# A graph network on one core: first sum pass over fewer positions, last pass reordered, edge pass stores on SyncE, loop bodies at block beginnings

## The chip, the cores and the metric

One core of a Trainium2 chip runs the whole kernel. The metric is the device time in microseconds. A core has TensorE (PE), VectorE (DVE), ScalarE (ACT), GpSimd (POOL) and SyncE (SP). SyncE and ScalarE issue plain DMAs, each on a queue of its own (q1 and q10 in the profile); GpSimd issues gathers and scatters by index on q0. Each engine runs its own list of instructions in order, and semaphores tie the lists together.

## The reference

x has 100000 rows of 64 channels; src and dst are 50000 edges, sorted by dst.

```
tgt, nbr = src, dst                       # edge_index = [src, dst]
h   = relu([x[tgt], x[nbr] - x[tgt]] @ W + b)
x   = layernorm(x + max(segment_max(h, tgt), 0))
deg = segment_sum(1, dst);  D = deg ** -0.5 (0 where deg is 0)
coeffs = softmax(W2 @ relu(W1 @ [mean of x by channel, mean, std, N, E] + b1) + b2)
result = coeffs[0] * x;  tx = x
for k in 1..5:
    tx = segment_sum(D[src] * D[dst] * tx[dst], src)
    result = result + coeffs[k] * tx
x   = layernorm(x + result)
```

## The kernel before

`build` calls, in this order: `count_and_place` (counts the edges of each node by one-hot matmuls, finds a position for each edge so that the edges of one source stand together, and writes edge records), `edge_pass`, `mixing` (the six coefficients), four times `sum_pass` (H5, H4, H3, H2) and `last_pass`. The polynomial is summed from the highest power down: each sum pass gathers, for each position, the rows of its dst node, weighs them, adds them up along the positions of one source with a scan, and writes them back to a table. Rows of 64 channels lie in `x1` (the normalised rows) and in two tables `tab[0]`, `tab[1]` with two columns of 64: the sum of the far rows, made once in the edge pass, and the running H.

Positions are ordered in three classes: sources that later powers need, sources that only the last sum needs, and the rest. `k.rounds` holds, found at run time, how many rounds of 1024 positions cover the first class (9 here) and the first two (25 here). H4, H3 and H2 run 9 rounds, H5 runs 25. The last pass has a main part of 25 rounds, with gather and scatter, and a tail of 24 rounds, with scatter alone.

In a sum pass a round is four groups of 256 positions. GpSimd issues two gathers a group, VectorE weighs and scans, TensorE turns the tile and turns it back, SyncE stores. Beside that, and without any tie to it, ScalarE makes the output of the 100000 nodes in 100 chunks (`chunks`, eight ACTIVATEs each, L1535, two loads and two stores on its own queue): H5 does 52 of them, the others 16 each.

The edge pass (L978 to L1328) runs 100 groups of 512 positions. A step s of it is written by `turns` as a list of (lag, function): the function is called for group s - lag. SyncE's `load` brings the records (`rows`, `behind`) and a chunk of x; it waits for `far_ready` of the group four before. VectorE's `ids` casts the ids that GpSimd's `gather` (four DMAs for nd, four for pair) needs. ScalarE's list is source, far, turned, pair_turned, give_sums, deviation, make_rows, and it issues the stores of the sums (to both tables) and of the rows (to x1) itself. TensorE's list is product, turn_back, turn, combine, sum_chunk, sum_rows. Four buffers (`NS`) hold four groups.

The last pass has the lists of L1837 (VectorE), L1749 (ScalarE) and L1721 (GpSimd: gather at lag 0, scatter at lag 4), by `staggered`, which works like `turns`.

All loops are `eng.Fori`: one engine, a body with its own counter and a branch back.

## Time and profile before

| | |
|---|---|
| time, median of 3 runs | 3960.89 us (3957.17 to 3962.97) |
| the profiled execution | 3958.88 us, its span 3957.1 us |
| busy in the span | PE 2071.7 us, DVE 2812.9 us, ACT 1992.6 us, POOL 2530.8 us |
| edge pass | 1413 to 2440 us |
| H5; H4, H3, H2 | 2482 to 2747 us; 102 us each |
| last pass | 3056 to 3957 us |

Names: `at_M` is tile `at` of the edge pass (suffix M), H of a sum pass, L of the last pass. "L1225" is a line of the kernel. "[1.04 <-ACT res_L L1744]" behind an instruction: its engine was idle 1.04 us before it, and ScalarE's instruction at line 1744 ended that; "<-issue" means that no other engine ended it. ACTq and SPq are instructions by which the engine issues DMAs; "x2" merges two of them, from the start of the first to the end of the last.

### The profile page before, as it was taken

The page shows a single profiled execution, that of the slowest core. Times are in us where ns is not written, and L with a number is a line of the kernel's source. Part 1 is how long each engine was busy: PE and PEld are TensorE (multiplying, and loading weights), DVE is VectorE, ACT ScalarE, POOL GpSimd, SP SyncE. Part 2 cuts the span into 40 slices and gives each one's busy share as a digit, 9 for nine tenths or more (in the row PEclk, how much of TensorE's full clock was granted, in tenths as well). Part 3 has the DMA queues.
Part 4 walks back from the last instruction along what each step waited for, and adds up shares of the span by engine and source line. Part 5 has one row for each costly group of instructions (what it writes and reads, how often), then busy time and mean ns, then how long its engine had stood idle before and what let it go on. Part 6 is the DMA issues. An engine that isn't in the chain of part 4 may idle for free. (4 is left out here: it accounts for less than half of the span.)

```text
span 3957.1 us, 70841 instructions
## 1 busy us (share of the span) xinstructions
PE 2071.7 (52%) x10111; PEld 1254.2 (32%) x10111; DVE 2812.9 (71%) x12909; ACT 1992.6 (50%) x4945; POOL 2530.8 (64%) x2627
## 2 busy tenths in 40 slices
PE   7996554777777756687677774343333111111000
PEld 5774442444444424454443342111111000000000
DVE  8999999888887757877877787444555555555443
ACT  7998884565665635555555453455443212212332
POOL 5666662555555567777777774676666666776555
PEclk9999997999999968867867776555555555555555
DMA  3213442555555545555555553787555222222221
GB/s 112 91 23 85 106 106 62 160 160 164 167 159 163 158 109 119 118 113 119 119 114 117 119 118 65 180 203 186 150 150 139 55 54 55 54 54 58 60 54 42
DMA packets 775244, 439.41 MB, mean 111 GB/s; under 512 B 546657, under 2 KB 654120, under 8 KB 775085
## 3 DMA queue, kind: packets, MB, share of 16 engines
q1 hardware_dynamic: 505364, 237.54, 23.1%
q0 software_dynamic: 82944, 84.52, 10.6%
q10 hardware_dynamic: 186902, 117.03, 10.2%
q14 instruction: 29, 0.24, 0.0%
q8 instruction: 5, 0.08, 0.0%
HBM read 261.53 MB, written 179.97 MB: 112 GB/s over the span
## 5 line engine op out<-in xcount | busy, mean ns | idle before, releaser
L937 POOL DMA_INDIRECT rec<-rec_sb,pos x392 | 389.0, 992 | 326.3 <-issue 314.8
L1715 POOL DMA_INDIRECT out_x<-res_L,to_L x392 | 388.6, 991 | 240.9 <-ACT res_L L1744 135.3
L1078 POOL DMA_INDIRECT nd_M<-nd,at_M x400 | 396.2, 990 | 143.4 <-issue 122.5
L1083 POOL DMA_INDIRECT pair_M<-x_ext,at_M x400 | 378.1, 945 | 122.0 <-issue 122.0
L855 PE MATMUL gps<-table,hiT 125*128 125x400 bf16 x1568 | 335.0, 362 | 180.2 <-DVE picked L789 179.1
L1535 ACT ACTIVATE node_H<-node_H,mean,M2n 125x64 f32<-125x64 f32 x800 | 275.9, 427 | 282.7 <-issue 204.4
L1105 PE MATMUL back_M<-ident,sums_M 128*128 128x128 f32 x784 | 235.5, 394 | 178.1 <-issue 178.1
L1601 PE MATMUL zT_H<-ident,z_H 128*64 128x128 f32 x416 | 126.3, 407 | 318.7 <-issue 234.9
L766 DVE SCALAR_TENSOR_TENSOR eq<-srcbc,recs,mask 128x128 bf16<-128x128 f32 (+3 forms) x392 | 196.0, 554 | 136.5 <-DMA srcbc<-src_rows 136.4
L1738 ACT ACTIVATE std_L<-M_L,coef 128x2 f32<-128x2 f32 x196 | 56.8, 290 | 457.8 <-DVE M_L L1828 457.6
L1855 PE MATMUL zT_L<-ident,z_L 128*64 128x128 f32 x200 | 60.7, 407 | 417.6 <-issue 312.1
L1514 POOL DMA_INDIRECT rows_H<-tab,at_H x216 | 204.9, 949 | 102.6 <-issue 58.4
L376 POOL DMA_INDIRECT rows_x<-in_x,at_x x196 | 187.6, 957 | 119.7 <-issue 66.0
L537 POOL DMA_INDIRECT rows_y<-in_x,at_y x196 | 186.7, 953 | 120.5 <-ACT edge_x L564 67.4
L855 PEld LDWEIGHTS gps<-table,hiT 125*128 125x128 bf16 x1568 | 156.8, 105 | 331.8 <-DVE picked L789 213.1
L1514 POOL DMA_INDIRECT rows_H<-x,at_H x200 | 189.3, 946 | 110.5 <-issue 59.2
L873 ACT ACTIVATE dist<-hibc,part 125x512 f32<-125x512 f32 x196 | 130.7, 714 | 254.6 <-DMA srcbc<-src_rows 254.5
L1197 ACT ACTIVATE row_M<-u_M,shift_M,rstd_M 128x64 f32<-128x64 f32 x392 | 140.6, 429 | 224.6 <-DVE shift_M L1316 224.6
L1105 PEld LDWEIGHTS back_M<-ident,sums_M 128*128 128x128 f32 x784 | 165.2, 260 | 267.1 <-issue 267.1
L1705 POOL DMA_INDIRECT rows_L<-tab,at_L x200 | 194.9, 975 | 77.3 <-issue 64.5
L597 PE MATMUL aps<-ohc_f,ohp_f 128*125 128x400 bf16 x784 | 155.8, 342 | 126.5 <-DVE ohp_f L508 126.5
L361 DVE TENSOR_SCALAR ohc<-iota,lo 128x400 bf16<-128x400 f16 x784 | 221.3, 323 | 0.0
(301 smaller groups left out, 7143.1 us busy)
## 6 DMA issues: line engine op xcount, KB each, us to landing
tab<-far_sum_M ACTq DMA_DIRECT2D x196, 256.0 KB
hibc_f<-dst_hi_rows SPq DMA_DIRECT2D x98, 256.0 KB
hibc<-hi_rows SPq DMA_DIRECT2D x98, 256.0 KB, 3.4
srcbc<-src_rows SPq DMA_DIRECT2D x98, 256.0 KB, 4.5
x_ext<-wide SPq DMA_DIRECT2D x100, 231.0 KB
wide<-in_x SPq DMA_DIRECT2D x100, 224.0 KB
chunk_M<-in_x SPq DMA_DIRECT2D x100, 224.0 KB
node_H<-in_x ACTq DMA_DIRECT2D x100, 224.0 KB
```

The source lines that it names most:

```text
L361: last = dve.tensor_scalar(ohc[:, u, j, w], k.iota[:], lo[:, w, t], None, ALU.is_equal)
L376: pool.indirect_dma_start(out=rows_x[:, s, j, :], out_offset=None, in_=d.x, in_offset=bass.IndirectOffsetOnAxis(ap=at[:, s, j:j + 1], axis=0),
L766: last = dve.scalar_tensor_tensor(eq[:, j, 0:n], srcbc[:, s, 0:n], recs[:, t, 1], mask[:, GPOS - n:GPOS], ALU.is_equal, ALU.mult, accum_ou ...
L855: last = pe.matmul(gps[j][:, 0:NR], hiT[:, s, h, j * P:(j + 1) * P], table[:, s, w, h], start=h + w == 0, stop=h + w == 2)
L937: pool.indirect_dma_start(out=d.rec, out_offset=bass.IndirectOffsetOnAxis(ap=pos[:, s, j:j + 1], axis=0), in_=rec[:, s, j, :], in_offset=N ...
L1078: pool.indirect_dma_start(out=nd[:, s, j, :], out_offset=None, in_=d.nd, in_offset=bass.IndirectOffsetOnAxis(ap=at[:, s, j, 0:1], axis=0), ...
L1083: pool.indirect_dma_start(out=pair[:, s, j, C:C + EXT], out_offset=None, in_=d.x_ext, in_offset=bass.IndirectOffsetOnAxis(ap=at[:, s, j, 1 ...
L1105: pe.matmul(back[s % 2][:, j, :], sums[:, s, j * P:(j + 1) * P], k.ident[:], start=True, stop=True)
L1514: pool.indirect_dma_start(out=rows[:, s, j, :], out_offset=None, in_=gather, in_offset=bass.IndirectOffsetOnAxis(ap=at[:, s, j:j + 1], axi ...
L1535: last = act.activation(node[:, s, j], node[:, s, j], ACT.Identity, scale=k.M2n[:, col], bias=k.mean2[:, col])
L1705: pool.indirect_dma_start(out=rows[:, s, j, :], out_offset=None, in_=d.tab[1], in_offset=bass.IndirectOffsetOnAxis(ap=at[:, s, j:j + 1], a ...
L1715: pool.indirect_dma_start(out=d.out, out_offset=bass.IndirectOffsetOnAxis(ap=to[:, s, j:j + 1], axis=0), in_=res[:, s, j, :], in_offset=No ...
```

## The change

- **Sum passes.** H5 runs over the first class only (the round count of the other passes). `x1` is gone. `tab[1]` has three columns (far sum, H, normalised row), and a new table `own` has two (far sum, row). H5 gathers from `own`. The chunks of idle nodes are dealt 24, 24, 24 and 28 instead of 52, 16, 16 and 16.
- **Last pass.** It gathers all three columns of `tab[1]`. ScalarE weighs the row part (`near_part`, two ACTIVATEs a group), VectorE adds it (`add_near`), in the place of what H5 did for the second class. `own` and `row` come in one DMA. VectorE's running_sum goes behind moments. On ScalarE target stands between deviation and result; in the tail all deviations go before all targets.
- **Edge pass.** The stores go from ScalarE to SyncE, in a function `give` at lag 3: three columns to tab[1], two to tab[0], and two single columns to `own`. make_rows goes from lag 2 to lag 3 and stands before deviation. The flags `ends` are written by VectorE straight into k.ends, and ScalarE copies them to `ends` for TensorE; VectorE loses the copy and a wait.
- **Loops.** Every loop that was `eng.Fori` is `repeat(eng, ...)`: with a prefetch hint for the branch back in each turn, and with the body's first instruction at slot 0 of an instruction block.
- The memsets and zero fills follow the new widths.

The diff, cut: the replacements of `eng.Fori` by `repeat` in the other loops, the zero fills, renamed semaphores and the `i * 32` that becomes `i * 16` are left out.

```diff
--- before.py
+++ after.py
@@ -114,6 +114,11 @@
         eng.lower_val(v)
     eng.wait_ge(k.begun, 1)
     return values
+
+def repeat(eng, start, end):
+
+    return eng.bass.Fori(start, end, engines=(eng.engine,), hint_back_edge=True, head_slot={eng.engine: 0})
 
 def node_dma(eng, sem, dst, src):
...
@@ -137,8 +142,9 @@
     d.x_ext = dram("x_ext", [N + 1, EXT], FP32)
     d.nd = dram("nd", [N + 1, 4], FP32)
 
-    d.x1 = dram("x1", [NPOS + P, C], FP32)
-    d.tab = [dram(f"tab{t}", [NPOS + P, 2 * C], FP32) for t in range(2)]
+
+    d.tab = [dram("tab0", [NPOS + P, 2 * C], FP32), dram("tab1", [NPOS + P, 3 * C], FP32)]
+    d.own = dram("own", [NPOS + P, 2 * C], FP32)
     with ExitStack() as keep:
         def sb(name, shape, dt=FP32):
             return keep.enter_context(nc.sbuf_tensor(name, shape, dt))
...
@@ -162,10 +168,10 @@
             with nc.psum_tensor("sums", [KN, BANK], FP32) as k.sums_ps:
                 edge_pass(nc, d, k)
                 mixing(nc, d, k)
-            sum_pass(nc, d, k, "H5", 5, gather=d.x1, chunks=(0, 52))
-            sum_pass(nc, d, k, "H4", 4, gather=d.tab[0], store=d.tab[1][:, C:2 * C], chunks=(52, 68))
-            sum_pass(nc, d, k, "H3", 3, gather=d.tab[1], store=d.tab[0][:, C:2 * C], chunks=(68, 84))
-            sum_pass(nc, d, k, "H2", 2, gather=d.tab[0], store=d.tab[1][:, C:2 * C], chunks=(84, NCH))
+            sum_pass(nc, d, k, "H5", 5, gather=d.own, chunks=(0, 24))
+            sum_pass(nc, d, k, "H4", 4, gather=d.tab[0], store=d.tab[1][:, C:2 * C], chunks=(24, 48))
+            sum_pass(nc, d, k, "H3", 3, gather=d.tab[1], store=d.tab[0][:, C:2 * C], chunks=(48, 72))
+            sum_pass(nc, d, k, "H2", 2, gather=d.tab[0], store=d.tab[1][:, C:2 * C], chunks=(72, NCH))
             last_pass(nc, d, k)
 
...
@@ -1064,9 +1069,20 @@
                 sp.wait_ge(chunk_summed[s], before)
                 node_dma(sp, chunk_in[s], lambda a, b: chunk[a:b, s], lambda a, b: by_column[a:b, columns(i, s), :])
 
-            with sp.Fori(0, NI) as i:
-                for s in range(NS):
-                    load(i, s)
+            def give(i, s):
+                again, = settle(sp, k, i + 1)
+                sp.wait_ge(far_back[s], again)
+                sp.wait_ge(row_ready[s], again)
+                sp.dma_start(records(d.tab[1], i, s), given[:, s]).then_inc(row_away[s], 16)
+                sp.dma_start(records(d.tab[0], i, s), given[:, s, :, 0:2 * C]).then_inc(row_away[s], 16)
+                sp.dma_start(records(d.own[:, 0:C], i, s), far_sum[:, s]).then_inc(row_away[s], 16)
+                sp.dma_start(records(d.own[:, C:2 * C], i, s), row[:, s]).then_inc(row_away[s], 16)
+
+            turns(sp, NI - 1, NS, (0, load), (3, give))
+            give(NI - 1, 1)
+            for s in range(NS):
+                groups = NI if s < 2 else NI - 1
+                sp.wait_ge(row_away[s], groups * 64)
 
         @block.gpsimd
         def _(pool):
...
@@ -1177,11 +1193,8 @@
 
             def give_sums(i, s):
                 act.wait_ge(u_done[s], i + 1)
-                act.wait_ge(sum_away[s], i * 32)
-                act.activation(far_sum[:, s, :, 0:C], back[s % 2][:, :, 0:C], ACT.Copy).then_inc(far_back[s], 1)
-                act.wait_ge(far_back[s], i + 1)
-                for t in d.tab:
-                    act.dma_start(records(t, i, s), far_sum[:, s]).then_inc(sum_away[s], 16)
+                act.wait_ge(row_away[s], i * 64)
+                act.activation(far_sum[:, s], back[s % 2][:, :, 0:C], ACT.Copy).then_inc(far_back[s], 1)
 
             def deviation(i, s):
                 act.wait_ge(M2_done[s], i + 1)
@@ -1192,28 +1205,23 @@
                 n, b = two_on(i, s)
                 act.wait_ge(shift_done[b], n + 1)
                 act.wait_ge(row_summed[s], i)
-                act.wait_ge(row_away[s], i * 16)
+                act.activation(ends[:, s], k.ends[:, tiles(i, s)], ACT.Copy)
                 for j in range(GT):
                     last = act.activation(row[:, s, j], u[:, s, j], ACT.Identity, scale=rstd[:, b, GT + j:GT + j + 1],
                                           bias=shift[:, b, GT + j:GT + j + 1])
                 last.then_inc(row_ready[s], 1)
-                act.wait_ge(row_ready[s], i + 1)
-                act.dma_start(records(d.x1, i, s), row[:, s]).then_inc(row_away[s], 16)
 
             act.wait_ge(begun, 1)
-            turns(act, NI - 1, NS, (1, source), (1, far), (0, turned), (1, pair_turned), (2, give_sums), (0, deviation),
-                  (2, make_rows))
-            for s in range(NS):
-                groups = NI if s < 2 else NI - 1
-                act.wait_ge(sum_away[s], groups * 32)
-                act.wait_ge(row_away[s], groups * 16)
+            turns(act, NI - 1, NS, (1, source), (1, far), (0, turned), (1, pair_turned), (2, give_sums), (3, make_rows),
+                  (0, deviation))
+            make_rows(NI - 1, 1)
 
         @block.vector
         def _(dve):
             dve.memset(srcs[:, NS - 1, GPOS:], -2.0)
             dve.memset(sums[:, NS - 1, GPOS - 1:GPOS], 0.0)
             dve.memset(st[:], 0.0)
-            dve.memset(far_sum[:, :, :, C:2 * C], 0.0)
+            dve.memset(given[:, :, :, C:2 * C], 0.0)
             dve.memset(pairT[0:C], 0.0)
             dve.memset(xT[C:EXT + 1, :, :], 1.0).then_inc(begun, 1)
             dve.memset(zero[:], 0.0).then_inc(zeroed, 1)
...
@@ -1462,9 +1468,10 @@
 
+
     NS = 4
     first = coef == 5
-    width = C if first else 2 * C
+    width = gather.shape[1]
     with ExitStack() as scope:
         def sb(nm, shape, dt=FP32):
             return scope.enter_context(nc.sbuf_tensor(f"{nm}_{name}", shape, dt))
@@ -1495,17 +1502,15 @@
         block = scope.enter_context(nc.Block())
 
         def rounds(eng):
-            column = 2 if first else 0
-            return eng.value_load(k.rounds[0:1, column:column + 1], min_val=2, max_val=ROUNDS)
+            return eng.value_load(k.rounds[0:1, 0:1], min_val=2, max_val=ROUNDS)
 
         def rounds_more(eng):
-            column = 3 if first else 1
-            return eng.value_load(k.rounds[0:1, column:column + 1], min_val=1, max_val=ROUNDS - 1)
+            return eng.value_load(k.rounds[0:1, 1:2], min_val=1, max_val=ROUNDS - 1)
 
         @block.gpsimd
         def _(pool):
             n = rounds(pool)
-            with pool.Fori(0, n) as i:
+            with repeat(pool, 0, n) as i:
                 for s in range(NS):
                     again, before = settle(pool, k, i + 1, i)
                     pool.wait_ge(at_ready[s], again)
@@ -1562,11 +1567,11 @@
                 dve.wait_ge(zT_done[s], i)
                 if first:
                     dve.wait_ge(gathered[s], i * (HT * 16) + HT * 16)
-                    of, weight = rows, k.nd[:, position_tiles(i, s), 0]
+                    of, weight = rows[:, s, :, C:2 * C], k.nd[:, position_tiles(i, s), 0]
                 else:
                     dve.wait_ge(value_ready[s], i + 1)
-                    of, weight = value, k.nd[:, position_tiles(i, s), 3]
-                dve.tensor_tensor(z[:, s], of[:, s], bc(weight, C), ALU.mult).then_inc(z_ready[s], 1)
+                    of, weight = value[:, s], k.nd[:, position_tiles(i, s), 3]
+                dve.tensor_tensor(z[:, s], of, bc(weight, C), ALU.mult).then_inc(z_ready[s], 1)
 
             def running_sum(i, s):
                 prev = (s - 1) % NS
...
+        near = sb("near", [P, NS, HT, C])
+        weighed = sb("weighed", [P, NS, HT, C])
+        Dk = sb("Dk", [P, NT])
         value, z = sb("value", [P, NS, HT, C]), sb("z", [P, NS, HT, C])
         sums = sb("sums", [C, NS, HPOS])
         ahead, y, res = sb("ahead", [P, NS, HT, C]), sb("y", [P, NS, HT, C]), sb("res", [P, NS, HT, C])
@@ -1664,6 +1675,7 @@
         zT, backT = ps("zT", [C, BANK]), ps("backT", [P, BANK])
         at_ready, gathered, value_ready, z_ready, zT_done = slots("at_ready", "gathered", "value_ready", "z_ready", "zT_done")
         scanned, backT_done, own_in, ahead_ready = slots("scanned", "backT_done", "own_in", "ahead_ready")
+        near_ready, weighed_ready = slots("near_ready", "weighed_ready")
         y_done, small, M2_done, std_done, shift_done = slots("y_done", "small", "M2_done", "std_done", "shift_done")
         to_ready, res_ready, away = slots("to_ready", "res_ready", "away")
         blank = sem("blank_L")
...
@@ -1684,14 +1696,13 @@
             def load(i, s):
                 before, = settle(sp, k, i)
                 sp.wait_ge(y_done[s], before)
-                sp.dma_start(own[:, s], position_rows(d.tab[0][:, 0:C], i, s)).then_inc(own_in[s], 16)
-                sp.dma_start(row[:, s], position_rows(d.x1, i, s)).then_inc(own_in[s], 16)
+                sp.dma_start(both_own[:, s], position_rows(d.own, i, s)).then_inc(own_in[s], 16)
 
             n, end = rounds(sp), rounds_end(sp)
-            with sp.Fori(0, n) as i:
+            with repeat(sp, 0, n) as i:
                 for s in range(NS):
                     load(i, s)
-            with sp.Fori(n, end) as i:
+            with repeat(sp, n, end) as i:
                 for s in range(NS):
                     load(i, s)
 
...
@@ -1731,6 +1742,14 @@
             def target(i, s):
                 act.wait_ge(away[s], i * (HT * 16))
                 act.activation(to[:, s], k.to[:, position_tiles(i, s)], ACT.Copy).then_inc(to_ready[s], 1)
+
+            def near_part(i, s):
+                act.wait_ge(gathered[s], i * (HT * 16) + HT * 16)
+                act.wait_ge(z_ready[s], i)
+                for j in range(HT):
+                    last = act.activation(near[:, s, j], rows[:, s, j, 2 * C:3 * C], ACT.Copy,
+                                          scale=Dk[:, ds(i * (NS * HT) + (s * HT + j), 1)])
+                last.then_inc(near_ready[s], 1)
 
             def deviation(i, s):
                 act.wait_ge(M2_done[s], i + 1)
...
@@ -1746,12 +1765,13 @@
                 last.then_inc(res_ready[s], 1)
 
             more, n, end = rounds_more(act), rounds(act), rounds_end(act)
-            staggered(act, more, NS, (0, target), (0, deviation), (1, result))
-            with act.Fori(n, end) as i:
+            act.wait_ge(blank, 3)
+            staggered(act, more, NS, (1, near_part), (3, deviation), (4, target), (4, result))
+            with repeat(act, n, end) as i:
+                for s in range(NS):
+                    deviation(i, s)
                 for s in range(NS):
                     target(i, s)
-                    deviation(i, s)
-                for s in range(NS):
                     result(i, s)
 
         @block.vector
...
@@ -1776,8 +1797,13 @@
             def weigh(i, s):
                 dve.wait_ge(zT_done[s], i)
                 dve.wait_ge(value_ready[s], i + 1)
-                dve.tensor_tensor(z[:, s], value[:, s], bc(k.nd[:, position_tiles(i, s), 3], C), ALU.mult
-                                  ).then_inc(z_ready[s], 1)
+                dve.tensor_tensor(weighed[:, s], value[:, s], bc(k.nd[:, position_tiles(i, s), 3], C), ALU.mult
+                                  ).then_inc(weighed_ready[s], 1)
+
+            def add_near(i, s):
+                dve.wait_ge(near_ready[s], i + 1)
+                dve.wait_ge(weighed_ready[s], i + 1)
+                dve.tensor_tensor(z[:, s], weighed[:, s], near[:, s], ALU.add).then_inc(z_ready[s], 1)
 
             def running_sum(i, s):
                 prev = (s - 1) % NS
...
@@ -1834,9 +1860,9 @@
                 dve.scalar_tensor_tensor(shift[:, s], total[:, s], -0.5, rstd[:, s], ALU.mult, ALU.mult
                                          ).then_inc(shift_done[s], 1)
 
-            staggered(dve, more, NS, (0, fetch), (1, mix), (3, add_ahead), (1, weigh), (3, whole_with_ahead), (2, running_sum),
-                      (3, moments), (3, spread), (4, shifts))
-            with dve.Fori(n, end) as i:
+            staggered(dve, more, NS, (0, fetch), (1, mix), (3, add_ahead), (1, weigh), (3, whole_with_ahead), (1, add_near),
+                      (3, moments), (2, running_sum), (3, spread), (4, shifts))
+            with repeat(dve, n, end) as i:
                 for s in range(NS):
                     whole_without(i, s)
                     moments(i, s)
```

## Rows read from the trace of the kernel before

**Rows 1.** The page: the span.
```profile
span 3957.1 us, 70841 instructions
```

**Rows 2.** Stages: length, busy us and instructions per engine, TensorE clock, DMA share, GB/s.
```profile
1413.00:2440.00 1027.00, 742.15 (x2957) 433.18 (x2958) 811.27 (x4086) 519.96 (x1383) 774.23 (x800) 0.76 0.52 115
...
2482.00:2747.00 265.00, 105.25 (x400) 46.94 (x400) 126.12 (x401) 143.41 (x416) 189.29 (x200) 0.50 0.83 199
2750.00:2852.00 102.00, 37.87 (x144) 16.89 (x144) 59.19 (x184) 44.22 (x128) 68.26 (x72) 0.50 0.57 150
3056.00:3625.00 569.00, 105.13 (x400) 46.85 (x400) 313.90 (x1599) 112.53 (x396) 391.60 (x395) 0.50 0.23 55
3625.00:3957.00 332.00, 0.00 (x0) 0.00 (x0) 147.56 (x1059) 103.89 (x389) 191.97 (x198) 0.50 0.22 54
```

**Rows 3.** Timeline, edge pass: start, length, engine, line, tiles, idle before and releaser.
```profile
1916.12 0.16 DVE L1225 CAST at_M<-rows_M 128x8 uint32<-128x8 f32 x1
1916.16 1.43 ACT L1197 ACTIVATE row_M<-u_M,shift_M,rstd_M 128x64 f32<-128x64 f32 x4 [2.62 <-DVE shift_M L1316]
...
1916.42 0.15 DVE L1236 TENSOR_TENSOR far_b_M<-shift_M,nd_M 128x4 f32<-128x4 f32 x1
...
1918.23 0.94 POOL L1078 DMA_INDIRECT nd_M<-nd,at_M  x1 [0.30 <-issue]
...
1918.85 1.42 ACT L1164 ACTIVATE pair_M<-rows_M,far_b_M,far_a_M 128x64 f32<-128x64 f32 x4
...
1920.50 0.40 SPq L1059 DMA_DIRECT2D rows_M<-rec  x1
...
1921.11 0.39 SPq L1062 DMA_DIRECT2D behind_M<-rec  x1
...
1921.76 0.38 ACT L1181 ACTIVATE far_sum_M<-back_M 128x256 f32<-128x256 f32 x1
...
1926.26 0.16 DVE L1225 CAST at_M<-rows_M 128x8 uint32<-128x8 f32 x1
...
1928.37 0.95 POOL L1078 DMA_INDIRECT nd_M<-nd,at_M  x1 [0.30 <-issue]
```

**Rows 4.** Timeline of ScalarE in the first of the three equal passes.
```profile
2787.01 2.76 ACT L1535 ACTIVATE node_H<-node_H,mean,M2n 125x64 f32<-125x64 f32 x8 [2.30 <-issue]
...
2802.18 2.76 ACT L1535 ACTIVATE node_H<-node_H,mean,M2n 125x64 f32<-125x64 f32 x8 [2.48 <-issue]
```

**Rows 5.** Timeline of ScalarE where that pass gives way to the next.
```profile
2853.76 2.43 ACT L1535 ACTIVATE node_H<-node_H,mean,M2n 125x64 f32<-125x64 f32 x7 [26.56 <-DMA node_H<-in_x]
```

**Rows 6.** Timeline of the last pass, main part.
```profile
3211.55 1.01 POOL L1715 DMA_INDIRECT out_x<-res_L,to_L  x1 [1.04 <-ACT res_L L1744]
...
3212.66 0.29 DVE L1779 TENSOR_TENSOR z_L<-value_L,nd_rec 128x128 f32<-128x128 f32 x1
...
3223.01 1.00 POOL L1715 DMA_INDIRECT out_x<-res_L,to_L  x1 [1.05 <-ACT res_L L1744]
```

**Rows 7.** DMA issues of the whole span: count, KB each, median us to landing.
```profile
hibc<-hi_rows SPq DMA_DIRECT2D x98, 256.0 KB, 3.4
srcbc<-src_rows SPq DMA_DIRECT2D x98, 256.0 KB, 4.5
...
x<-row_M ACTq DMA_DIRECT2D x98, 128.0 KB, 2.2
```

**Rows 8.** DMA queues from 1500 to 2400 us: packets, MB, share of 16 engines.
```profile
q10 hardware_dynamic: 139904, 57.82, 23.5%
q1 hardware_dynamic: 106480, 34.80, 18.7%
q0 software_dynamic: 22605, 12.70, 10.0%
```

**Rows 9.** Timeline of the last pass, tail.
```profile
3712.10 0.28 ACT L1738 ACTIVATE std_L<-M_L,coef 128x2 f32<-128x2 f32 x1
...
3713.92 0.97 POOL L1715 DMA_INDIRECT out_x<-res_L,to_L  x1 [3.21 <-ACT res_L L1744]
```

75 lines of the change are left out of this document (37 added, 38 removed).

## The prediction

> **What bounds the kernel now.** I read the stages first, because a share over the whole span mixes eleven blocks with different limits. [rows 1] has the span, 3957.1 us; the profiled execution is 3958.88 us and the median of the runs 3960.89, so 1.8 us lie around the span and the median is 2.0 us above the profiled one. I predict from 3958.9 and add 2 at the end. [rows 2] cuts the span: the edge pass from 1413 to 2440, the first sum pass (H5) from 2482 to 2747, one of the three equal sum passes behind it (102 us), and the last pass in its main part (569 us) and its tail (332 us). The three stages ahead of 1413 are changed in their loop heads only.
>
> In the edge pass the reader should look at GpSimd [rows 3]. Eight gathers make a group of 512 positions; one group begins at 1918.23 and the next at 1928.37, and what stands before both is 0.30 us of "issue": no engine releases them, the gathers run back to back, 10.14 us a group. VectorE has the same pace: the ids of one group are cast at 1916.12 and those of the next at 1926.26. GpSimd starts on a group 2.1 us after its ids are there (1916.12 to 1918.23). So GpSimd sets the pace, and the others have 2.1 us in hand.
>
> In H5 and the passes behind it two engines are near the pace. GpSimd issues 8 gathers a round, 200 in the 265 us of H5 and 72 in the 102 us of a pass behind it [rows 2]: 0.95 us each (189.29 / 200) and 0.30 between, 10 us a round. ScalarE makes the "idle" nodes in chunks: [rows 4] has the first ACTIVATE of chunks at 2787.01 and 2802.18 with two between them, 15.17 / 3 = 5.06 us a chunk: 2.76 us of ACTIVATEs and 2.3 us in which it issues four DMAs. At the end of the first of the three equal passes ScalarE sits idle for 26.56 us [rows 5], its 16 chunks done, while GpSimd's 9 rounds run out.
>
> In the main part of the last pass GpSimd's two scatters and two gathers per group take 5.2 us; two groups take 3223.01 - 3211.55 = 11.46 us, and the wait that is left is a wait for ScalarE's result, 1.04 us [rows 6].
>
> **The change part by part. 1. The shorter first pass and the chunks.** H5 runs 9 rounds instead of 25, the count of the other passes (200 gathers against 72). By GpSimd alone that takes 16 x 10.3 = 165 us away. But the 52 chunks of H5 don't go away: they are dealt 24, 24, 24 and 28 over four passes. A pass that must make 24 chunks holds ScalarE for the present 16-chunk time plus 8 x 5.06 us. Now the next pass begins 26.56 us after the last chunk's ACTIVATEs; of these about 6.5 us would remain in any case (the stores are issued and land, some 3 us with the 2.2 of a like store in [rows 7], then the barrier and the first load, which I put at 3.5). So 20 us of the 40.5 are free, and a pass of 24 chunks takes 102 + 40.5 - 20 = 122.5 us, one of 28 takes 142.7. Sum of the four: 3 x 122.5 + 142.7 = 510, against 265 + 3 + 3 x 102 = 574 now. **-62 us**, not -165: ScalarE is late next. The wider gather (512 B a row instead of 256) is what the other passes do already. Bounds: -50 (contention) to -75.
>
> **2. The edge pass.** It now writes 768 + 512 + 256 + 256 bytes a position instead of 512 + 512 + 256, that is 896 KB a group for 640. The stores move from ScalarE's queue to SyncE's, four a group, and `make_rows` goes from lag 2 to lag 3. ScalarE loses three issues (1.5 us) and its wait for the shift; GpSimd, which is the pace, gets nothing from that. ScalarE gets one small copy (about 0.2 us) and VectorE loses one (0.15): hidden, both have slack.
>
> What costs is the place on SyncE. The order there becomes load(n), give(n-3), load(n+1), and give(n-3) waits for row_ready(n-3). ScalarE makes these rows in its step n, behind `turned(n)`, which needs load(n). So behind the waiting instruction stands the load of the very next group, for which VectorE (ids) and TensorE (turn) wait, and then GpSimd. Before, the load issued at 1920.50 [rows 3] was set free by the far rows of 1918.85: a load ran three groups ahead. Now there is a loop of one step, and I add it up from ids(n), with [rows 3]:
> - ids at 1916.12, the factors of the far rows are done at 1916.42 + 0.15: 0.45 us. ScalarE's work from the far rows (1918.85) to the end of the sums' copy (1921.76 + 0.38) is 3.29 us, through TensorE's two turns, and can now start at once, since the rows of 1916.16 no longer stand ahead. Then the copy 0.2 and the rows 1.43 (same length as at 1916.16). Together 5.4 us, and 0.15 until SyncE issues its first store.
> - The queue. A 128 KB store lands 2.2 us after its issue [rows 7]. [rows 8] gives the time that the transfers take of 16 engines: q10, the very stores that move, 23.5% of 900 us for 57.82 MB, 3.66 us per MB; q1, 4.8 us per MB. So 1.7 us of the 2.2 are fixed. The four stores (0.917 MB) take 3.36 us and the two loads (0.139 MB) 0.67; with GpSimd's queue (q0) taking 10.0% of the engines beside them, 4.4 us. Landing: 5.55 + 1.7 + 4.4 = 11.65, and 0.1 to the next ids.
>
> **T = 11.8 us a group against 10.14**, and GpSimd's 2.1 us in hand don't help, since the loop is closed and the delay comes again with each group. 100 groups, of which 96 pay: 96 x 1.66 = **+159 us**. Bounds: below, if loads and stores did not stand behind each other in the queue, only SyncE's issues count (pitch 0.6 us between 1920.50 and 1921.11; four stores 2.2 us) and then the load alone, 2.2 + 0.6: 5.55 + 2.2 + 2.8 + 0.1 = 10.65, +49 us. And if the 5.4 us were shorter too, 10.2: nothing. Above, the price of hibc and srcbc [rows 7]: two 256 KB transfers on SyncE's queue, issued half a microsecond apart, land after 3.4 and 4.5 us, so the second needs 1.6 us more, 160 KB per us: 1032 KB then take 6.4 us, T = 13.8, +350 us. I take q10's own price, as these are the same stores.
>
> That second landing also shows that what is issued later on one queue lands later. The Trainium skill, "DMA: Bandwidth & Descriptors", section "Queues, rings and completion order", says that each issuing engine owns one ring on each of the 16 DMA engines, and that "on each SDMA engine descriptors are consumed in ring order". By this rule, which speaks against moving stores ahead of loads, T is the 11.8 above; the trace agrees (3.4 against 4.5 us).
>
> **3. The last pass, main part.** VectorE gets one more tensor_tensor of 128x128 a group, 0.29 us (z_L in [rows 6]), about 0.25 of pitch, on the path from the gather's landing to the shifts. ScalarE's two more ACTIVATEs a group run beside VectorE's first four instructions, but `target` now stands between deviation and result: +0.15. The gathered row is 768 B instead of 512, about +0.1. The path of two groups grows from 11.46 to 11.96: 25 rounds of four groups, 25 x 1.0 = **+25 us**. Bounds: +5 (scan and waits arranged better) to +40. The merged load of own and row takes one DMA a group off SyncE; nobody waits for it: nothing.
>
> **4. The tail.** GpSimd idles 3.21 us a round for the result [rows 9]: the last scatter lands, target, deviation (0.28), result. The deviations now go ahead, so 0.15 to 0.3 us a round leave the path: 24 x 0.18 = **-4 us**.
>
> **5. Loop heads.** Each loop on each engine gets a prefetch hint each turn and begins at a block. No row shows such a hint. The nearest is what a back edge costs now: the chunk behind one has 2.48 us idle before it, another 2.30 [rows 4], 0.2 us. So 0 to 0.2 us a turn on the pacing engine, some 250 turns: -10 (a nearer branch target) to +50, with the entries of eleven blocks among it. I take **+15**.
>
> Sum: 3958.9 - 62 + 159 + 25 - 4 + 15 = 4091.9, and 2 to the median: **4094 us**, 3.4% slower.
>
> **Rivals.** (a) GpSimd stays the pace of the edge pass: the load after give(n-3) still comes in time, because ScalarE, freed of three issues and of a wait, makes the rows earlier than I chain them, or the transfers pass each other. For it: the 2.1 us in hand. Against: the sum 10.65 even with no queueing. It decides below T = 10.2: 3958.9 - 62 + 25 - 4 + 15 = 3933, and 3935 for the median, **faster** by 0.7%. (b) Issue counts, queueing doesn't: T = 10.65, 3935 + 49 = 3984. (c) The dear queue, T about 13: 4094 + 115 = 4209. (d) ScalarE doesn't bound the sum passes, because chunks with fewer gathers beside them are faster: but its 2.3 us between chunks are its own issues, so at most -20 more.
>
> **Chances.** Forecast (T from 11.0 to 12.4, 4015 to 4155) 0.62; (a) 0.20, of it 0.02 within 0.2%; (b) and what lies between it and the forecast 0.13, of it 0.03 within; (c) 0.05. About 0.2% (8 us) is what a measurement of this kernel can tell from no change. Faster 0.18, same 0.05, slower 0.77. The range leaves out (c) and the faster half of (a): 3932 to 4155; the forecast's own is 4015 to 4155.
>
> **What would show it.** In the profile after: idle time of GpSimd in the edge pass put down to VectorE's at_M (now all "issue"), VectorE's ids waiting for the rows' DMA, ids 11 to 12.4 us apart; SyncE's longest wait on ScalarE's rows; the edge pass about 1185 us. H5 about 122 us with ScalarE busy in chunks to its end and GpSimd idle at the ends. The main part of the last pass 590 to 600 us. Wrong would be: at_M without a DMA wait and an edge pass of 1027 us; then the sum ends near 3935.

## The result and the profile after

The changed kernel takes **4134.92 us** (median of 8 runs, 4128.72 to 4143.59); the kernel before takes 3959.17 us on the same chip. The ratio is **1.0444, 95% interval 1.0431 to 1.0457**: slower by 4.4%. Predicted were 4094 us, in a range of 3932 to 4155. The sign and the mechanism of the loss were right, and the net is 41 us short. Behind that stand two terms that were off by more, in opposite directions: the edge pass by 129 us and the tail of the last pass by 62.

The page of the changed kernel: the span, the busy time of each engine, and TensorE's granted clock in 40 slices.

```profile
span 4135.1 us, 70364 instructions
## 1 busy us (share of the span) xinstructions
PE 2264.9 (55%) x9855; PEld 1336.2 (32%) x9855; DVE 2740.6 (66%) x12654; ACT 2040.1 (49%) x5243; POOL 2397.4 (58%) x2499
...
PEclk9999998999999755555555555555555555555555
```

No engine is busy for more than two thirds of the span, and GpSimd has less to do than before. The stages, in the form of [rows 2]: length, busy us of PE, PEld, DVE, ACT and POOL (instructions), TensorE's clock, DMA share, GB/s.

```profile
1421.00:2728.00 1307.00, 1003.54 (x2958) 545.30 (x2959) 813.18 (x3986) 512.91 (x1481) 758.29 (x800) 0.52 0.47 109
2774.00:2899.00 125.00, 37.70 (x144) 16.89 (x144) 46.29 (x145) 66.18 (x192) 68.25 (x72) 0.50 0.76 193
2899.00:3021.00 122.00, 37.83 (x144) 16.88 (x144) 57.36 (x184) 66.19 (x192) 68.29 (x72) 0.50 0.58 160
...
3143.00:3285.00 142.00, 37.83 (x144) 16.85 (x144) 57.68 (x180) 77.21 (x224) 68.44 (x72) 0.50 0.55 151
3287.00:3865.00 578.00, 104.81 (x398) 46.69 (x398) 319.64 (x1675) 160.64 (x589) 389.87 (x392) 0.50 0.24 65
3868.00:4135.00 267.00, 0.00 (x0) 0.00 (x0) 145.00 (x1068) 110.36 (x392) 193.05 (x199) 0.50 0.22 67
```

The edge pass does the same 800 gathers, with nearly the same busy time on GpSimd (758 us, 774 before), in 1307 us instead of 1027. Cut at the first gather of each stage and at the last scatter of the last pass's main part, the 178 us between the two spans go like this:

| stage | before, us | after, us | difference | predicted |
|---|---|---|---|---|
| up to the edge pass | 1419.2 | 1426.0 | +7 | +15, with all loop heads |
| edge pass and mixing | 1064.2 | 1352.2 | **+288** | +159 |
| four sum passes | 573.9 | 510.0 | **-64** | -62 |
| last pass, main part | 574.7 | 588.1 | **+13** | +25 |
| last pass, tail | 325.1 | 258.7 | **-66** | -4 |

One turn of the edge pass after the change, from the timeline (the place of [rows 3]): start, length, engine, line, tiles, and the idle time before with what ended it.

```profile
2020.92 0.17 DVE L1233 CAST at_M<-rows_M 128x8 uint32<-128x8 f32 x1 [4.69 <-DMA behind_M<-rec]
...
2021.59 1.43 ACT L1180 ACTIVATE pair_M<-rows_M,far_b_M,far_a_M 128x64 f32<-128x64 f32 x4 [4.08 <-DVE far_b_M L1243]
2021.84 0.94 POOL L1094 DMA_INDIRECT nd_M<-nd,at_M  x1 [3.39 <-issue]
...
2024.97 0.38 ACT L1197 ACTIVATE given_M<-back_M 128x256 f32<-128x256 f32 x1
...
2025.34 1.42 ACT L1210 ACTIVATE given_M<-u_M,shift_M,rstd_M 128x64 f32<-128x64 f32 x4
...
2026.99 0.42 SPq L1076 DMA_DIRECT2D tab<-given_M  x1
2027.60 0.41 SPq L1077 DMA_DIRECT2D tab<-given_M  x1
...
2028.11 0.65 SPq L1078 DMA_DIRECT2D own<-given_M  x1
...
2028.95 0.42 SPq L1079 DMA_DIRECT2D own<-given_M  x1
...
2029.62 0.79 SPq L1064 DMA_DIRECT2D rows_M<-rec  x1
...
2030.62 0.49 SPq L1067 DMA_DIRECT2D behind_M<-rec  x1
...
2034.11 0.17 DVE L1233 CAST at_M<-rows_M 128x8 uint32<-128x8 f32 x1 [4.74 <-DMA behind_M<-rec]
```

This is the closed loop of the prediction. VectorE gets the ids at 2020.92, ScalarE has the rows at 2026.76, SyncE has waited for them and issues four stores and only then the load, and the load's landing ends VectorE's wait for the next ids at 2034.11. What the engines wait for from 1500 to 2700 us (engine, line, waited for: us in total, times, longest), SyncE's queue last:

```profile
DVE at_M L1233 <- DMA behind_M<-rec: 425.2, 92, 5.5
POOL nd_M L1094 <- issue: 394.3, 369, 4.2
ACT pair_M L1180 <- DVE far_b_M L1243: 370.7, 92, 5.2
...
SPq L1075 <- ACT given_M L1210: 696.1, 92, 8.5
```

Ninety-two turns, 13.0 us each, and in each SyncE stands 7.6 us in front of ScalarE's rows, with the load of the next group behind it. GpSimd's wait is put down to "issue" here, but its first gather of a group starts 0.92 us after VectorE's ids each time.

### The profile page after: what moved, and what is told of

Read it like the earlier page. It is cut to its first block and busy times, and to the rows that moved or that the text cites. A ratio compares the mean times of both kernels' runs of the same rounds, so it can differ in the third digit from the quotient of the medians.

```text
span 4135.1 us, 70364 instructions
## 1 busy us (share of the span) xinstructions
PE 2264.9 (55%) x9855; PEld 1336.2 (32%) x9855; DVE 2740.6 (66%) x12654; ACT 2040.1 (49%) x5243; POOL 2397.4 (58%) x2499
## 5 line engine op out<-in xcount | busy, mean ns | idle before, releaser
L1094 POOL DMA_INDIRECT nd_M<-nd,at_M x400 | 381.0, 953 | 441.5 <-issue 421.7
L942 POOL DMA_INDIRECT rec<-rec_sb,pos x392 | 388.9, 992 | 328.7 <-issue 317.6
L1180 ACT ACTIVATE pair_M<-rows_M,far_b_M,far_a_M 128x64 f32<-128x64 f32 x396 | 142.0, 429 | 397.7 <-DVE far_b_M L1243 397.7
L1233 DVE CAST at_M<-rows_M 128x8 uint32<-128x8 f32 x100 | 17.1, 171 | 453.2 <-DMA behind_M<-rec 453.2
L1121 PE MATMUL back_M<-ident,sums_M 128*128 128x128 f32 x784 | 280.9, 462 | 1.2 <-issue 1.2
L1121 PEld LDWEIGHTS back_M<-ident,sums_M 128*128 128x128 f32 x784 | 220.7, 328 | 109.1 <-issue 102.7
L1606 PE MATMUL zT_H<-ident,z_H 128*64 128x128 f32 x288 | 87.4, 407 | 307.2 <-DVE z_H L1574 154.7
L1122 PEld LDWEIGHTS back_M<-Wd,pairT_M 128*128 128x128 f32 x784 | 213.8, 332 | 0.0
```

The costliest lines, as they stand in the source:

```text
L942: pool.indirect_dma_start(out=d.rec, out_offset=bass.IndirectOffsetOnAxis(ap=pos[:, s, j:j + 1], axis=0), in_=rec[:, s, j, :], in_offset=N ...
L1094: pool.indirect_dma_start(out=nd[:, s, j, :], out_offset=None, in_=d.nd, in_offset=bass.IndirectOffsetOnAxis(ap=at[:, s, j, 0:1], axis=0), ...
L1121: pe.matmul(back[s % 2][:, j, :], sums[:, s, j * P:(j + 1) * P], k.ident[:], start=True, stop=True)
L1122: last = pe.matmul(back[s % 2][:, j, C:2 * C], pairT[:, s % 2, j * P:(j + 1) * P], k.Wd[:, C:2 * C], start=False, stop=True, skip_group_ch ...
```

## The experiments

All are compared by their ratio to the kernel before, run on the same chip; a difference of 0.001 is 4 us. Differences between two experiments of less than about 0.0025 lie within their intervals.

### e1: the stores one turn later

```
-            turns(sp, NI - 1, NS, (0, load), (3, give))
+            turns(sp, NI - 1, NS, (0, load), (4, give))
+            give(NI - 1, 0)
             give(NI - 1, 1)
```

> The kernel after, with SyncE's stores of the edge pass one turn later: load(n), then give(n-4) instead of give(n-3). The rows of n-4 were made in ScalarE's turn n-1, so no load stands behind rows of its own turn any more. Theory (a loop of one turn: load(n+1) behind give(n-3) behind the rows of turn n behind load(n)): the loop is open, GpSimd paces the edge pass again at 10.2 us a group instead of 13.1, the pass goes from 1307 back to about 1030 us, TensorE's granted clock there rises, and the kernel takes 4135 - 275 = about 3860 us, less than either. Rival 1 (the 256 KB more of stores per group fill the queue or the engines, whatever the order): the pitch stays at 12 to 13 us, the kernel at 4040 to 4135 us. Rival 2 (TensorE at the 1.2 GHz level stretches the group, the order is secondary): the pitch falls only to 11.5 to 12.5.

3860.75 us, ratio **0.9728** (0.9712 to 0.9744). That is 283 us less than the changed kernel and 2.7% less than the one before. The window from 1500 to 2400 us of e1, and VectorE's ids and GpSimd's first gathers in it:

```profile
1500.00:2400.00 900.00, 678.90 (x2644) 399.44 (x2644) 709.72 (x3529) 463.50 (x1326) 682.21 (x707) 0.74 0.60 143
```

```profile
L1095 POOL DMA_INDIRECT nd_M<-nd,at_M x353 | 342.0, 969 | 109.9 <-issue 109.9
...
L1234 DVE CAST at_M<-rows_M 128x8 uint32<-128x8 f32 x88 | 16.9, 192 | 0.0
```

707 gathers in 900 us are 10.2 us a group, at 143 GB/s instead of 112; nothing is waited for before the ids. One changed number, the lag, gives back the whole 280 us, with all the added volume still moved. Rival 1 (volume) falls. So does rival 2, which had the pitch at 11.5 to 12.5 us: with the order alone changed the pitch is 10.2, and TensorE's granted clock rose with it, from 0.51 to 0.74.

### e5 and e9: each half of the move alone

e5 issues the same four stores from ScalarE, behind deviation; e9 leaves them on SyncE at lag 3 and makes the rows in the old turn:

```
-(2, give_sums), (3, make_rows), (0, deviation))
-make_rows(NI - 1, 1)
+(2, give_sums), (0, deviation), (2, make_rows))
```

> The kernel after, with the same four stores of the edge pass issued by ScalarE behind deviation, still for group n-3; SyncE has only the loads. The tables, the rows a turn later and the volume stay as in after. Theory (the loop goes through SyncE's order): loads run ahead again, ScalarE has the four issues (some 2.5 us a group) beside 5 us of ACTIVATEs and stays under GpSimd's 10.2 us; the kernel takes 3860 to 3900 us, as with stores one turn later. Rival (the larger volume or the rows a turn later are the cause): 4050 us and more.

> The kernel after, with ScalarE's rows of the edge pass back in the turn of before (group n-2, behind deviation); SyncE still stores group n-3 behind load(n). Theory (the loss needs both, the stores on SyncE and the rows a turn later): the rows of n-3 are then made in turn n-1, no load waits for work of its own turn, GpSimd paces at 10.2 us, the kernel takes 3855 to 3875 us as e1 and e5 do. Rival (the stores on SyncE are enough by themselves, as they stand ahead of the load in its queue): 3950 to 4100 us.

e5: 3856.80 us, ratio **0.9731** (0.9710 to 0.9752). e9: 3856.29 us, ratio **0.9721** (0.9704 to 0.9737). Both are as fast as e1. So neither the queue of SyncE nor the later rows cost anything alone: the loss needs a store that waits, in the order of SyncE, for rows of the same turn. In e9 the stores still stand ahead of the load in SyncE's queue (first store at 1917.90, load at 1920.80), and that alone doesn't hurt: the rows that the stores wait for are made in the turn before the one whose load stands ahead of them, so the next load lands in time, and VectorE is never idle in front of its ids (0 us from 1500 to 2400). SyncE still stands 4.7 us a turn in front of ScalarE's rows there (422.6 us in 89 turns), so its wait by itself says nothing; what counts is whether somebody needs the load behind it.

### e6 and e7: what in the loop has a price

A fifth store ahead of the load, to a table nobody reads, of 16 partitions (e6, the first line) or of all 128 (e7, the second). The new table and the higher counts that the waits need are left out here:

```
+                sp.dma_start(records(d.spare, i, s)[0:16], given[0:16, s]).then_inc(row_away[s], 16)
+                sp.dma_start(records(d.spare, i, s), given[:, s]).then_inc(row_away[s], 16)
```

> The kernel after, with a fifth store per group on SyncE ahead of the next load, of 16 partitions only (48 KB, to a table that nobody reads): an issue more, hardly a volume more. Theory (closed loop: everything between the rows and the next load's landing counts in full, the issue of 0.6 us and the transfer of 48 KB, 0.19 us at 3.85 us per MB): 96 x 0.6 to 0.8 = 58 to 77 us more, about 4200 us. Rival 1 (the queue's transfers set the landing and issues hide beside them, as my sum had it: four issues count nothing): 96 x 0.19 = 18 us more, 4155 us. Rival 2 (the queue is full and each issue waits for an old one's end): over 100 us more.

> The kernel after, with a fifth store per group on SyncE ahead of the next load, of the whole 384 KB (to a table that nobody reads): an issue and 0.39 MB more. Theory (closed loop in which the load lands behind all stores of its queue): 0.393 MB x 3.85 us = 1.5 us by the transfers on top of an issue of 0.6 if both count (96 x 2.1 = 200 us, 4340 us), 96 x 1.5 = 145 us (4285 us) if the issue is hidden. Rival (stores of another table and the load pass each other, only issues count): as with the small fifth store, 58 us more, about 4195 us.

e6: 4153.18 us, ratio **1.0477** (1.0460 to 1.0495), 13 us more than the changed kernel; my theory of 58 to 77 us was wrong, and its rival 1 (issues hide beside the transfers, 18 us) fits. e7: 4259.55 us, ratio **1.0754** (1.0736 to 1.0773), 123 us more; the sum that counts transfers alone had 145. The edge pass, from its first gather to its last, took 1301.3 us in the changed kernel, 1312.4 in e6 and 1417.4 in e7. Between e6 and e7 lie 344 KB a group and 105 us: 1.09 us in each of 96 turns, **3.2 us per MB**. The ids of a turn in e6 and in e7:

```profile
2012.35 0.40 SPq L1065 DMA_DIRECT2D rows_M<-rec  x1
2012.95 0.40 SPq L1068 DMA_DIRECT2D behind_M<-rec  x1
...
2015.65 0.17 DVE L1235 CAST at_M<-rows_M 128x8 uint32<-128x8 f32 x1 [4.57 <-DMA behind_M<-rec]
```

```profile
2010.72 0.43 SPq L1065 DMA_DIRECT2D rows_M<-rec  x1
...
2015.51 0.17 DVE L1235 CAST at_M<-rows_M 128x8 uint32<-128x8 f32 x1 [6.09 <-DMA behind_M<-rec]
```

SyncE issues at the same intervals in both (from the first store to the load 3.66 and 3.68 us); only the landing behind the larger store is later (ids 3.30 and 4.79 us after the load's issue here, 3.35 and 4.47 on the median of the turns from 1500 to 2390 us). So the load does land behind what was issued before it on its queue. The semaphore updates in the traces say the same: in the changed kernel's turn above, the last of the fourth store is at 2032.04 and the first of the load at 2032.86. That is what the Trainium skill says in "DMA: Bandwidth & Descriptors", section "Queues, rings and completion order" (each of the 16 engines takes the descriptors of a ring in order); e7 agrees, by the 1.09 us.

### e3: the old dealing of the chunks

```
-chunks=(0, 24) ... (24, 48) ... (48, 72) ... (72, NCH)
+chunks=(0, 52) ... (52, 68) ... (68, 84) ... (84, NCH)
```

> The kernel after, with the idle nodes' chunks dealt to the four sum passes as before: 52, 16, 16 and 16 instead of 24, 24, 24 and 28. Theory (ScalarE's 5.06 us a chunk bound each pass as soon as it has more than some 20 chunks): H5 takes 124.8 + 28 x 5.06 = 266 us, the three behind it 102 to 103 each, 573 in all instead of 510: the kernel is at 4135 + 63 = about 4198 us, and the first pass's fewer gathers have brought nothing at all by themselves. Rival 1 (GpSimd's gathers bounded H5; the chunks go faster with fewer gathers beside them, 4 us each): H5 about 215, the kernel 4145 us. Rival 2 (dealing makes no difference): 4135 us.

4216.27 us, ratio **1.0634** (1.0616 to 1.0651), 75 us more than the changed kernel. H5 takes 265.8 us from its first gather (2781.48) to the next pass's (3047.30), though GpSimd has issued its 72 gathers by 2876.73. These are the 265 us of [rows 2], where H5 had 200 gathers. The sum passes take 583.0 us, against 573.9 before the change: **fewer gathers in the first pass alone bring nothing**; it takes the dealing too. The dealing alone was not run, but it can't be the whole gain either: GpSimd's 200 gathers of before stretch over 253 us (2483.43 to 2736.80), so H5 would have stayed about as long with 24 chunks. Two bounds lay on top of each other there, and both had to go. The chunks of e3's H5, on ScalarE:

```profile
2799.86 0.91 ACTq L127 DMA_DIRECT2D out_x<-node_H  x2
2800.96 0.96 ACTq L127 DMA_DIRECT2D node_H<-in_x  x2
2802.15 2.76 ACT L1540 ACTIVATE node_H<-node_H,mean,M2n 125x64 f32<-125x64 f32 x8 [2.45 <-issue]
...
2807.10 2.76 ACT L1540 ACTIVATE node_H<-node_H,mean,M2n 125x64 f32<-125x64 f32 x8 [2.19 <-issue]
```

### e8 and e11: fewer issues per chunk

e8 (on e1) makes the load and the store of a chunk one DMA of 125 partitions each, instead of 112 and 13; e11 (on e1) only the load. This is the edit of the load; the waits' counts, and the store of e8, change accordingly:

```
-node_dma(act, node_in[s], lambda a, b: node[a:b, s], lambda a, b: by_column[0][a:b, columns(i, s), :])
+act.dma_start(node[:, s], by_column[0][:, columns(i, s), :]).then_inc(node_in[s], 16)
```

> The stores of the edge pass one turn later (e1), and in the four sum passes one DMA of 125 partitions for each load and each store of an idle chunk instead of two (112 and 13): two issues a chunk on ScalarE instead of four. Theory (ScalarE's issues bound the sum passes: 2.76 us of ACTIVATEs and 2.3 us of four issues a chunk): a chunk takes 3.9 us, passes of 24 chunks fall to GpSimd's 102 us, the one of 28 to 110, 416 us for the four instead of 510: the kernel takes 3860 - 94 = about 3766 us. Rival 1 (an issue of 125 partitions costs as much as the two it replaces): 3860 us. Rival 2 (chunks wait for their loads to land, not for the issue): 3840 to 3860 us.

> As e1, and in the sum passes only the load of an idle chunk is one DMA of 125 partitions; its store stays two (112 and 13). From e8: the single store landed only after some 6 us, and the load of the slot's next chunk waited for it. Theory (ScalarE's issues set the pace as long as nothing is late: one issue of 0.57 us less a chunk, 4.5 us instead of 5.06, and a load has two turns to land): passes of 24 chunks 109 us instead of 122, all four about 455 instead of 510, the kernel 3805 us. Rival (a DMA of 125 partitions goes through few of the engines and holds up the stores behind it in the same rings): as slow as e8 or slower, 3890 to 3920 us.

e8: 3910.38 us, ratio **0.9864** (0.9848 to 0.9881), 54 us **more** than e1; theory and both rivals missed. The issue became cheap, 0.29 us, and the landing dear:

```profile
2700.31 0.29 ACTq L1544 DMA_DIRECT2D out_x<-node_H  x1
...
2706.85 0.28 ACTq L1535 DMA_DIRECT2D node_H<-in_x  x1
2707.28 2.76 ACT L1541 ACTIVATE node_H<-node_H,mean,M2n 125x64 f32<-125x64 f32 x8 [1.87 <-DMA out_x<-node_H]
```

The load at 2706.85 waits for its slot's old store, the one issued at 2700.31: 6.5 us. The gathers suffer too: H5's 72 take from 2498.53 to 2639.21, 141 us, against 94 in e1; in the three passes behind it they take 113 to 118 us against 91 to 93. The Trainium skill, "DMA: Bandwidth & Descriptors", section "Why a DMA increments its semaphore by 16 and not by 1", states that a DMA is spread over the largest number of engines, up to 16, that divides the slowest dimension on both sides. By that rule, as an estimate, 112 partitions go over 16 engines and 125 over 5. The trace of e8 agrees with the 5: the DMA updates of the chunks' semaphores are 150 for 25 loads, six each, of which one comes within 0.7 us of the issue and five 4 to 10 us after it; in e1 a chunk's two loads have 30 together. The last update comes, on the median, 6.6 us after the issue for a store of e8 and 7.5 for a load, against 2.4 and 3.5 for the pair of 112 and 13 in e1.

e11: 3854.17 us, ratio **0.9708** (0.9692 to 0.9724), within the error of e1, where the theory had 3805 us and the rival 3890 to 3920: neither came true. A chunk does take 4.4 us instead of 5.06 (21 of them from 2631.80 to 2723.43), as the theory said, and ScalarE is done early:

```profile
2748.83 2.76 ACT L1541 ACTIVATE node_H<-node_H,mean,M2n 125x64 f32<-125x64 f32 x8 [22.65 <-DMA node_H<-in_x]
```

In e1 that idle time at a pass's end is 6.65 us. But the gathers of a pass now take 108 to 113 us instead of 91 to 94, and VectorE waits for them to land (52.9 us in the gathers' part of one pass, 35.6 in e1's), so that the four passes end at 505 us instead of 511. What ScalarE gave, the slower gathers took.

### e2: the tail's order alone, in the kernel before

```
                 for s in range(NS):
-                    target(i, s)
                     deviation(i, s)
                 for s in range(NS):
+                    target(i, s)
                     result(i, s)
```

> The kernel before, with ScalarE's tail of the last pass alone in the order of the changed kernel: all four deviations, then target and result of each group, instead of target and deviation of each group and then all results. Theory from the trace after (a target waits for the landing of its group's scatters; in the old order deviation(1) to (3) and so all results stand behind the landing of the last scatter, in the new one only the result of the same group does): a round goes from 13.1 to 10.2 us, the tail from 332 to about 268 us, the kernel to about 3959 - 64 = 3895 us. Rival (my prediction: target(3) stays ahead of result(0), the round loses 0.18 us): 3955 us. Second rival (the tail became shorter through the wider load or the block starts of the loops, not through the order): 3959 us, tail 332 us.

3900.06 us, ratio **0.9834** (0.9817 to 0.9850), 66 us less. It is the whole gain of the tail. The end of a round of targets before, and then the order of the changed kernel:

```profile
3711.99 0.20 ACT L1733 ACTIVATE to_L<-to 128x2 uint32 x1 [2.17 <-DMA out_x<-res_L,to_L]
...
3712.29 2.74 ACT L1744 ACTIVATE res_L<-y_L,shift_L,rstd_L 128x64 f32<-128x64 f32 x8
```

```profile
3966.63 0.29 ACT L1757 ACTIVATE std_L<-M_L,coef 128x2 f32<-128x2 f32 x1 [0.18 <-DVE M_L L1854]
3966.83 0.19 ACT L1744 ACTIVATE to_L<-to 128x2 uint32 x1
3966.86 0.97 POOL L1726 DMA_INDIRECT out_x<-res_L,to_L  x1 [0.30 <-issue]
3966.93 0.76 ACT L1763 ACTIVATE res_L<-y_L,shift_L,rstd_L 128x64 f32<-128x64 f32 x2
...
3970.39 0.20 ACT L1744 ACTIVATE to_L<-to 128x2 uint32 x1 [1.70 <-DMA out_x<-res_L,to_L]
3970.50 0.76 ACT L1763 ACTIVATE res_L<-y_L,shift_L,rstd_L 128x64 f32<-128x64 f32 x2
```

Before, the results of all four groups (x8) stand behind the last target, which has waited for the last landing. After, each target waits for the landing of its own group's scatters, and the group's result follows it at once, so a result is ready for group 0 while group 3's scatters are still under way. GpSimd has 0.30 us before every scatter where [rows 9] had 3.21 once a round; a round takes 10.2 us instead of 13.1.

### e4: plain loops

```
-    return eng.bass.Fori(start, end, engines=(eng.engine,), hint_back_edge=True, head_slot={eng.engine: 0})
+    return eng.Fori(start, end)
```

> The kernel after, with plain loops as before: no hint at the back edge and no loop body at the beginning of an instruction block, on all engines. Theory (heads and hints cost little and what they cost falls mostly on entries): in the edge pass GpSimd and VectorE wait for a loop through SyncE and ScalarE that holds one back edge in four groups, so the kernel is within 12 us of 4135, and the stages ahead of the edge pass are 5 to 7 us shorter. Rival (heads and hints save an instruction fetch on each back edge, as meant): slower, 0.2 to 0.5 us in each of some 250 turns of the pacing engines, 4185 to 4260 us. Second rival (they are what made the edge pass slow): 4000 us or less.

4142.44 us, ratio **1.0445** (1.0428 to 1.0463), against 1.0444: heads and hints together are worth nothing that can be measured. The first gather is at 26.67 us instead of 31.82, so they cost 5 us at the kernel's start. At the edge pass that can't be seen any more: the stage before it, GpSimd's 392 scatters at L942, spans 694 to 714 us over the runs shown here.

### e10: the last pass without the near part

`near_part` and `add_near` are taken out, and `weigh` writes z itself; the rest is e1.

> As e1 (stores one turn later), and the last pass without the part of the node's own neighbours (near_part on ScalarE and add_near on VectorE are left out, so that part of the result is missing); gathers, loads and order as in e1. The main part of the last pass takes about 578 us in after and 568 in before. Theory A (my sum: one VectorE instruction a group on the path, 0.25 us, 100 groups, and the rest 5 to 10 us): 25 us less than e1, about 3835 us, so that the reordering must have given some 15 us back. Theory B (the added instruction lies beside waits): within 8 us of e1, 3853 to 3868 us. Theory C (ScalarE's two instructions stand in front of deviation and cost more): over 40 us less, under 3820 us.

3853.14 us, ratio **0.9710** (0.9694 to 0.9726), 7 us less than e1, which lies within the intervals; in the traces, one of each, the main part takes 584.4 instead of 589.6 us. Theory B holds: the added instructions cost some 5 us, not 25. The other 8 of the +13 belong to the wider gather and the order, which I didn't separate.

### e12: what a group needs last is done first

On e9, in the last pass's main part:

```
-(act) (1, near_part), (3, deviation), (4, target), (4, result)
+(act) (4, target), (4, result), (1, near_part), (3, deviation)
-(dve) (0, fetch), (1, mix), ... (3, spread), (4, shifts)
+(dve) (4, shifts), (0, fetch), (1, mix), ... (3, spread)
```

> As e9 (rows of the edge pass not later), and in the main part of the last pass what a group needs last is done first in a turn: VectorE's shifts of n-4 ahead of its wait for the landing of the gather of n-1, and ScalarE's target and result of n-4 ahead of near_part of n-1. In e9 GpSimd waits 53.8 us in 500 us for these results (0.62 us a group), since the shifts stand at the end of a turn that begins with the gather's landing. Theory (the results are then always ready, GpSimd goes through two scatters and two gathers a group without a gap, 5.2 us instead of 5.8): 100 groups, 50 to 60 us less than e9's 3856, about 3800 us, less than any kernel so far. Rival (the gather's landing comes round as the bound: the gather of n waits for at or z, and VectorE's turn of 3.3 us and the landing of 1.8 us stay in line): within 10 us of e9, 3846 to 3860 us.

3784.97 us, ratio **0.9590** (0.9574 to 0.9606): 52 us less than e9, 4.1% less than the kernel before, the fastest here. The scatters in some 450 us of the main part, e9 and then e12 (count, busy us, mean ns, idle us before and its releaser):

```profile
L1725 POOL DMA_INDIRECT out_x<-res_L,to_L x155 | 156.4, 1009 | 92.7 <-ACT res_L L1762 48.8 <-issue 43.9
```

```profile
L1725 POOL DMA_INDIRECT out_x<-res_L,to_L x169 | 169.0, 1000 | 51.5 <-issue 51.2 <-DVE at_L L1788 0.3
```

The wait for ScalarE's result is gone; what is left is 0.3 us in front of each. The main part takes 530 us instead of 589, and GpSimd is its bound. VectorE's and ScalarE's lists were changed together, so the share of each is not shown.

## Why the prediction was right, and where its steps were off

**The sum passes (-62, measured -64).** All of its steps held: GpSimd's fewer gathers don't bound H5, ScalarE's 5.06 us a chunk do (28 chunks more make H5 141 us longer in e3, 5.04 each), and the passes took 124.8, 121.6, 122.3 and 141.4 us where I had 122.5 three times and 142.7. In the place of the 26.56 us of [rows 5] ScalarE idles 6.64 us, where I left 6.5:

```profile
3145.22 2.76 ACT L1540 ACTIVATE node_H<-node_H,mean,M2n 125x64 f32<-125x64 f32 x8 [6.64 <-DMA node_H<-in_x]
```

**The edge pass (+159, measured +288).** The mechanism was right, and e1, e5 and e9 show it from three sides. Rivals (a) and (b) fall. The term that was mis-sized is T: 11.8 us predicted, some 13.1 measured, and each 0.1 us is worth 10 us.
- From the ids to the end of the rows: I had 5.4 us, it took 5.84 (2020.92 to 2026.76). The far rows started after 0.67 us instead of 0.45, and from their start to the end of the sums' copy it took 3.76 us instead of 3.29, of which 0.85 are a wait for TensorE's turn of the pair (0.25 before). The four matmuls of that turn (pT_M) took 1.09 us in this group, at a granted clock of 0.50, the 1.2 GHz level, and 0.63 us in the group of [rows 3], at 0.91; that is as much as the 0.47 us. Over the pass they took 422 ns each against 349 (1500 to 2400 us). No run holds the clock alone.
- From the first store's issue to the next ids: I had 6.1 + 0.1 us, it took 7.12 (2026.99 to 2034.11). Two errors are in this. The transfers were priced too high: I had 4.4 us for 1.056 MB and GpSimd's share; at the 3.2 us per MB between e6 and e7 they take 3.4. And what is not transfer was too low: 7.12 less 3.4 are 3.7 us, where I had **1.7**, taken from one store that lands by itself.
- Where that time lies, the trace tells. The fourth store's last semaphore update, at 2032.04, comes 5.05 us after the first store's issue, and my sum had 1.7 + 3.36 = 5.06 for the stores: in sum they came out right. The load comes 2.07 us behind them, where I had 1.0 (its 0.67 and GpSimd's share); on the median of the turns from 1500 to 2390 us it is 5.1 and 1.9. So the piece that was too small is **the load behind the stores**. It isn't its issue: in e6 `behind` is issued 4.26 us after the first store instead of 3.63, and the ids come 2.70 us after it instead of 3.49. `behind` had landed 2.2 us after its issue before the change, with no store ahead of it, and lands 3.3 us after it now (medians). Why it takes that long stays open.
- Four issues at no cost of their own was right (e6), though I no longer believed it when I wrote e6's expectation. The landings on the page, in the place of [rows 7], would have misled as well:

```profile
tab<-given_M SPq DMA_DIRECT2D x98, 384.0 KB, 2.7
...
tab<-given_M SPq DMA_DIRECT2D x98, 256.0 KB, 3.4
own<-given_M SPq DMA_DIRECT2D x196, 128.0 KB, 3.3
```

A store of 384 KB is there 2.7 us after its issue. At 3.2 us per MB its transfer is 1.26 us, which leaves 1.4 fixed. It is the chain of them in front of a load that costs.

**The last pass, main part (+25, measured +13).** Two groups take 11.60 us (below), where [rows 6] had 11.46 and I expected 11.96; over the main part it is 11.61 against 11.35 on average. The added VectorE instruction was put on the path; e10 finds it almost beside it, 5 us for 100 groups.

```profile
3430.05 1.01 POOL L1726 DMA_INDIRECT out_x<-res_L,to_L  x1 [1.50 <-ACT res_L L1763]
...
3441.65 1.01 POOL L1726 DMA_INDIRECT out_x<-res_L,to_L  x1 [1.50 <-ACT res_L L1763]
```

**The tail (-4, measured -66).** Here the step itself failed. I saw that GpSimd idles 3.21 us a round for the result, and read the chain as "the last scatter lands, target, deviation, result", with only deviation taken out of it. But in the old order all results stood behind target(3), and target(3) behind the landing of the last scatter; in the new one result(0) stands behind target(0) alone, whose scatters landed long before. I priced the instruction that moved (0.28 us) and not the wait that it stood behind. e2 shows the order alone to be worth the whole gain.

**Heads and hints (+15, measured about 0).** +7 up to the edge pass, 5 of them at the start; e4 finds nothing over the whole. It lies within the bounds that I gave.

By the terms, the sum was +133 us and the spans differ by 178. The edge pass was priced 129 us too low, the tail 62 too high, the main part 12 and the heads 8: the net hit the range because two errors partly cancelled, not because each term was that good.

## What to carry to other kernels

When a waiting instruction moves to another engine's queue, ask in which turn what it waits for is made: if that is the same turn, and the engine issues the next turn's load behind it, the loop is closed and every microsecond in it counts, whatever any engine's busy time says; one turn of lag opens it again (283 us here, for one number). Before a pass is made shorter for one engine, look at what another still has to do in it: the shorter H5 was worth nothing with the chunks dealt as before. In an order written out by hand, move a wait's whole shadow in your mind, not the instruction: two of the edits here (e2, 66 us, and e12, 52 us) only change what stands behind a landing.

## What the runs showed of the hardware that I had not expected

- In a queue that is kept filled, an issue of 48 KB more costs 0.12 us a turn, while 344 KB more cost 1.09 us, 3.2 us per MB; the price that I took from the share of the engines in [rows 8], 3.66 us per MB, was 15% too high.
- One DMA of 125 partitions (250 KB) is issued in 0.29 us, where two of 112 and 13 take 0.8 to 1.0 together, but it lands after some 6.6 us (store) or 7.5 us (load) instead of 2.4 or 3.5, and the gathers of H5 beside such DMAs take 141 us instead of 94 (e8).
- TensorE's granted clock in the edge pass was 0.77 before, 0.74 in e1 and 0.81 in e9, with groups 10.2 us apart, and 0.51 in the changed kernel, with groups 13.0 us apart, for the same products of a group (windows from 1500 to 2400 us). It changes with the loop here; how much it adds to the loop, no run separates.
